# A two-layer GAT: expanded rows are summed on TensorE, and the running maximum and the weighing are rearranged

## The diff under test

- TensorE adds the gathered rows to the expanded target rows: two identity matmuls of 512 columns write a group's gathered rows into the two PSUM banks of `expd`, and the four one-hot matmuls accumulate on top. VectorE's add and its buffer go, and ScalarE's Relu reads PSUM. The expansion therefore waits for the gather.
- Slots with no edge gather an extra table row whose linear part is -1e30, so the mask and its addition to the scores go. Scores are stored in the order heads, slots.
- The constants of each chunk for the pass over the slots are put together once in the preparation, stored in DRAM, and loaded by one DMA for each chunk; four small TensorE operations and four ScalarE copies for each chunk go. The backward pass works with one scan instead of a scan and several corrections. ScalarE copies both sets of carries for the transposes, and takes a Relu before the factor's exponential.
- VectorE weighs three slots of a group, GpSimd one. The sums follow seven steps after the expansion instead of eight, and the chunk's operations stand at other places of the queues.

```diff
-LAG = 2 * WG
+LAG = 2 * WG - 1
+LINE = H * (K + 1) + P
...
-        tab_d = dram("gather_table", [NP, XW], FP32)
+        tab_d = dram("gather_table", [NP + 1, XW], FP32)
+        line_d = dram("chunk_lines", [NW, LINE], FP32)
...
+                    dve.tensor_reduce(LOWC, RST[:, :, 0:P], AX, ALU.min).then_inc(lows_ready, 1)
+                    link(dve.memset(LINES, -BIG))
+                    dve.memset(NO_EDGE[:, 0:D], 0.0)
+                    dve.memset(NO_EDGE[:, D:XW], -BIG).then_inc(edge_ready, 1)
+                    dve.wait_ge(turned, 1)
+                    link(dve.tensor_copy(NEAR, psum_off[0:NW, P:P + 1]))
+                    dve.tensor_copy(LINES[:, 0:H * (K + 1)].rearrange("p (h k) -> p h k", h=H)[:, :, 1:K + 1],
+                                    psum_off[0:NW, 0:P].rearrange("p (h k) -> p h k", h=H))
+                    dve.tensor_scalar(LINES[:, H * (K + 1):], iota_row[0:NW, :], NEAR, 0.0, ALU.add, ALU.is_equal).then_inc(lines_ready, 1)
...
-                                weigh(pool, a, 0, 2).then_inc(by_pool, 1)
+                                weigh(pool, a, 0, 1).then_inc(by_pool, 1)
...
                         def expand(q):
                             tiles = tiles_of(pe, 2 * q, 2)
+                            pe.wait_ge(gathered[q % RING], 64 * (q // RING + 1))
+                            if q >= 2:
+                                pe.wait_ge(relu_ready, 2 * (q - 1))
+                            for k in range(2):
+                                pe.matmul(expd[q % 2][:, k, :].rearrange("p (g n) -> p g n", g=2), ident[:, :], slots(q, 2 * k, 2 * k + 2)[:, :, 0:D],
+                                          start=True, stop=False)
                             pe.wait_ge(hot_t, q + 1)
-                            if q >= 2:
-                                pe.wait_ge(z_ready, q - 1)
                             for g in range(G):
                                 ins = pe.matmul(expd[q % 2][:, g // 2, (g % 2) * D:(g % 2 + 1) * D], OHT[:, q % 2, g * P:(g + 1) * P],
-                                                TARGET[:, bass.ds(tiles[g // 2], 1), :], start=True, stop=True)
+                                                TARGET[:, bass.ds(tiles[g // 2], 1), :], start=False, stop=(g % 2 == 1))
                             ins.then_inc(expanded, 1)
...
-                            u = t // WG - 1
-                            if 0 <= u < NW and t % WG == 0:
+                            u = chunk_at(t, WG)
+                            if u is not None:
+                                pe.wait_ge(scored, WG * u + groups(u))
                                 if u:
-                                    pe.wait_ge(handed, u)
-                                for k, row in enumerate((LOW_ROW, GAP_ROW, NEXT_ROW)):
-                                    pe.transpose(row, STATIC[:, k, u:u + 1], ident[:, :])
-                                pe.matmul(OPEN_ROW, STATIC[:, 3, u:u + 1], ident[:, 0:P].rearrange("p (h k) -> p h k", h=H)[:, :, 0],
-                                          start=True, stop=True).then_inc(statics, 1)
-                                pe.wait_ge(barred, u + 1)
-                                pe.transpose(BY_ROW, BARRED[:, :, :].rearrange("p h k -> p (h k)"), ident[:, :]).then_inc(by_row, 1)
-                            if 0 <= u < NW and t % WG == 1:
+                                    pe.wait_ge(shifted, 2 * u)
+                                pe.transpose(BY_ROW, SC[:, u % 2].rearrange("p h k -> p (h k)"), ident[:, :]).then_inc(by_row, 1)
+                            u = chunk_at(t, WG + 1)
+                            if u is not None:
                                 pe.wait_ge(ends_ready, u + 1)
-                                pe.transpose(LAST_ROW, FWD[:, P - 1:P], ident[:, :])
-                                pe.transpose(FIRST_ROW, BWD[:, 0:1], ident[:, :]).then_inc(in_rows, 1)
-                            if 0 <= u < NW and t % WG == 2:
-                                pe.wait_ge(carried, u + 1)
-                                pe.transpose(CARRIED[:, 0:1], LEFTS, ident[0:1, 0:1])
-                                pe.transpose(CARRIED[:, 1:2], RIGHTS, ident[0:1, 0:1])
-                                pe.wait_ge(drops, u + 1)
-                                pe.matmul(FACTOR, HOT[:, :], DROP, start=True, stop=True).then_inc(grow_ready, 1)
-                            if 0 <= u < NW and t % WG == 3:
-                                pe.wait_ge(maxima, u + 1)
-                                pe.transpose(FINAL, BWD[:, :], ident[:, :]).then_inc(final, 1)
+                                pe.transpose(by_head(LASTS)[:, :, 1:K + 1], FWD[:, P:P + 1], ident[:, :])
+                                pe.transpose(by_head(FIRSTS)[:, :, 1:K + 1], BWD[:, 0:1], ident[:, :]).then_inc(in_rows, 1)
                             a = t - LAG
                             if 0 <= a < NG:
                                 pe.wait_ge(hots, a + 1)
...
                                 for g in range(G):
                                     ins = pe.matmul(sums[g // 2][:, 0:RW], OH[:, a % 2, g, :], slots(a, g, g + 1)[:, 0, :], start=(g % 2 == 0), stop=(g % 2 == 1))
                                 ins.then_inc(summed, 1)
+                            if u is not None:
+                                pe.wait_ge(copied, u + 1)
+                                pe.transpose(CARRIED[:, 0:1], ENDS[:, 0:P], ident[0:1, 0:1])
+                                pe.transpose(CARRIED[:, 1:2], ENDS[:, P:2 * P], ident[0:1, 0:1])
+                                pe.matmul(FACTOR, LN[0:1, u % 2, KX:KX + P], DROP, start=True, stop=True).then_inc(grow_ready, 1)
+                            u = chunk_at(t, WG + 2)
+                            if u is not None:
+                                pe.wait_ge(maxima, u + 1)
+                                pe.transpose(FINAL, BWD[:, 0:P], ident[:, :]).then_inc(final, 1)
...
-                        def add(q):
-                            dve.wait_ge(gathered[q % RING], 64 * (q // RING + 1))
-                            dve.wait_ge(expanded, q + 1)
-                            if q >= 2:
-                                dve.wait_ge(relu_ready, 2 * (q - 1))
-                            dve.tensor_tensor(Zv[:, q % 2].rearrange("p k (g n) -> p k g n", g=2), expd[q % 2][:, :, :].rearrange("p k (g n) -> p k g n", g=2),
-                                              slots(q, 0, G)[:, :, 0:D].rearrange("p (k g) n -> p k g n", k=2), ALU.add).then_inc(z_ready, 1)
-
-                        def score(q):
+                        def product(q):
+                            if q == WG * (NW - 1):
+                                dve.memset(SC[:, (NW - 1) % 2, :, G * groups(NW - 1):], -BIG)
                             dve.wait_ge(relu_ready, 2 * q + 2)
                             TR = Tv[:, q % 2, :, :, 0:C]
                             dve.tensor_tensor(TR, TR, VEC[:, 2, :].rearrange("p (h c) -> p h c", h=H).unsqueeze(1).broadcast_to([P, G, H, C]),
                                               ALU.mult).then_inc(weighted, 1)
+
+                        def score(q):
+                            k = G * (q % WG)
                             dve.wait_ge(weighted, q + 1)
-                            at = G * H * (q % WG)
-                            dve.tensor_reduce(SC[:, q // WG % 2, at:at + G * H], T[:, q % 2, :].rearrange("p (g c) -> p g c", c=C + 1),
-                                              AX, ALU.add).then_inc(scored, 1)
-
-                        def bar(u):
-                            n = G * groups(u)
-                            dve.wait_ge(scored, WG * u + groups(u))
-                            if u:
-                                dve.wait_ge(shifted, 2 * u)
-                            dve.tensor_tensor(BARRED[:, :, 0:n], SC[:, u % 2, 0:n * H].rearrange("p (k h) -> p h k", h=H),
-                                              MASK[:, K * u:K * u + n].unsqueeze(1).broadcast_to([P, H, n]), ALU.add).then_inc(barred, 1)
+                            dve.tensor_reduce(SC[:, q // WG % 2, :, k:k + G].rearrange("p h k -> p k h"), Tv[:, q % 2], AX, ALU.add).then_inc(scored, 1)
 
                         def ends(u):
                             dve.wait_ge(by_row, u + 1)
                             if u:
                                 dve.wait_ge(final, u)
-                            dve.tensor_scalar(HOT[:, :], iota_row[0:1, :], NLOC[0:1, K * u:K * u + 1], 0.0, ALU.add, ALU.is_equal)
-                            link(dve.tensor_tensor_scan(FWD[:, :], RST[:, u, 0:P], BY_ROW, -BIG, ALU.add, ALU.max))
-                            dve.tensor_tensor_scan(BWD[:, ::-1], RST[:, u, 1:P + 1][:, ::-1], FWD[:, ::-1], -BIG, ALU.add, ALU.max).then_inc(ends_ready, 1)
+                            link(dve.tensor_tensor_scan(FWD[:, 1:P + 1], RST[:, u, 0:P], BY_ROW, -BIG, ALU.add, ALU.max))
```

(117 more changed lines are left out.)

106 lines of the change are left out of this document (52 added, 54 removed).

## What the kernel has to compute

```python
def _gatv2_layer(x, src, dst, Wl, Wr, att, b):
    n = x.shape[0]
    xl = (x @ Wl).reshape(n, H, C)
    xr = (x @ Wr).reshape(n, H, C)
    e = jax.nn.leaky_relu(xl[src] + xr[dst], NEG_SLOPE)
    score = jnp.einsum('ehc,hc->eh', e, att)
    smax = jax.ops.segment_max(score, dst, num_segments=n)
    ex = jnp.exp(score - smax[dst])
    denom = jax.ops.segment_sum(ex, dst, num_segments=n)
    alpha = ex / jnp.maximum(denom[dst], 1e-16)
    out = jax.ops.segment_sum(alpha[:, :, None] * xl[src], dst, num_segments=n)
    return out.reshape(n, H * C) + b
...
for Wl, Wr, att, b in ((Wl0, Wr0, att0, b0), (Wl1, Wr1, att1, b1)):
    tmp = _gatv2_layer(x, src, dst, Wl, Wr, att, b)
    x = x + jax.nn.gelu(tmp, approximate=False)
return x
...
edge_index = jnp.stack([src, dst])
x = _layernorm(x + _L0_gnn_ref(x, src, dst, edge_weight, L0_gnn_W, L0_gnn_b), axis=-1)
x = _layernorm(x + _L1_gnn_ref(edge_index, x, ...), axis=-1)
return x
```

## The kernel as it stood

| | before |
|---|---|
| median of 3 runs | 3183.73 us (3182.7 to 3184.38) |
| the profiled execution: its own time | 3180.84 us |
| its span in the profile | 3179.0 us |
| PE, PEld busy | 1889.2 us, 1398.0 us |
| DVE busy | 2060.5 us (65% of the span) |
| ACT busy | 1254.1 us |
| POOL busy | 1827.0 us (57%) |
| edge stage of the first GAT layer, stretch from 1210 to 1960 us | DVE busy 654.93 us of 750, POOL 554.52, PE 516.77, ACT 440.35 |

### Its profile

How to read it: one execution, slowest core, us unless ns; L and a number is a source line. 1 busy time by engine, 2 the same in 40 slices (tenths; PEclk the granted TensorE clock), 3 DMA queues, 4 the chain that set the end, 5 groups by cost and what they waited for, 6 DMA issues and landing times. The chain is left out here.

```text
span 3179.0 us, 30599 instructions
## 1 busy us (share of the span) xinstructions
PE 1889.2 (59%) x6768; PEld 1398.0 (44%) x6768; DVE 2060.5 (65%) x3765; ACT 1254.1 (39%) x2954; POOL 1827.0 (57%) x1707
## 2 busy tenths in 40 slices
PE   0045445444499967576777777636476767676750
PEld 0033333323377754355555555523355555555530
DVE  5531111111266547699999999867599999999957
ACT  0013222222100015466565656524466656665530
POOL 0336666666400024577778777543577777777715
PEclk9977666667799988788887888758688888888855
DMA  1123343333498613333333333311333333333412
GB/s 63 20 66 107 107 106 103 106 100 105 119 264 262 206 51 93 83 95 93 92 92 95 94 92 91 60 42 58 97 92 96 93 92 94 96 92 94 87 35 88
DMA packets 208684, 311.55 MB, mean 98 GB/s; under 512 B 33553, under 2 KB 167614, under 8 KB 208543
## 3 DMA queue, kind: packets, MB, share of 16 engines
q0 software_dynamic: 64512, 171.82, 20.0%
q1 hardware_dynamic: 144031, 138.16, 15.9%
HBM read 243.69 MB, written 72.63 MB: 100 GB/s over the span
## 5 line engine op out<-in xcount | busy, mean ns | idle before, releaser
L952 POOL DMA_INDIRECT gath<-gather_table,SRCI x880 | 997.0, 1133 | 258.8 <-issue 225.6
L1009 PE MATMUL p_sums<-gath,OH 128*128 128x272 f32 x1760 | 638.9, 523 | 437.6 <-DVE gath L933 414.9
L1009 PEld LDWEIGHTS p_sums<-gath,OH 128*128 128x128 f32 x1760 | 421.9, 251 | 578.1 <-issue 468.0
L525 POOL DMA_INDIRECT rows_by_src<-gath,node x440 | 430.9, 979 | 258.0 <-issue 130.8
L971 PE MATMUL p_expd<-node,OHT 128*128 x1760 | 486.6, 426 | 48.6 <-ACT OHT L1139 27.8
L501 PE MATMUL p_expd<-X,OHT 128*128 x880 | 309.0, 519 | 330.5 <-ACT gath L514 171.4
L971 PEld LDWEIGHTS p_expd<-node,OHT 128*128 128x128 f32 x1760 | 393.1, 224 | 136.5 <-issue 56.2
L501 PEld LDWEIGHTS p_expd<-X,OHT 128*128 128x128 f32 x880 | 222.3, 262 | 416.9 <-issue 375.1
L1145 ACT ACTIVATE work<-work 128x1024 f32<-128x1024 f32 x220 | 231.5, 1052 | 345.8 <-DVE work L1027 334.7
L933 POOL TENSOR_TENSOR gath<-gath 128x512 f32<-128x512 f32 x220 | 233.8, 1065 | 229.6 <-ACT gath L1172 227.0
L514 ACT ACTIVATE gath<-p_expd,node 128x256 f32<-128x256 f32 x440 | 171.2, 477 | 466.8 <-remote 300.5
(11 more groups left out here) (238 smaller groups left out, 2166.9 us busy)
## 6 DMA issues: line engine op xcount, KB each, us to landing
gath<-rows_by_src SPq DMA_DIRECT2D x122, 514.0 KB
LBC<-local_rows SPq DMA_DIRECT2D x330, 128.0 KB
gath<-gather_table,SRCI POOLq DMA_INDIRECT x880
rows_by_src<-gath,node POOLq DMA_INDIRECT x440
gather_table<-gath SPq DMA_DIRECT2D x50, 132.0 KB, 1.7
node<-gather_table SPq DMA_DIRECT2D x10, 640.0 KB
x<-X SPq DMA_DIRECT2D x5, 640.0 KB
gath<-x SPq DMA_DIRECT2D x1, 3200.0 KB
```

Of the source, the lines that this page charges most:

```text
L525: pool.indirect_dma_start(sup_d[:, :], bass.IndirectOffsetOnAxis(POSI[:, i:i + 1], 0), U[:, q % 4, g, :], None, bounds_check=EP - 1, oob_i ...
L952: pool.indirect_dma_start(ROWS[:, i % (RING * G), 0:XW], None, tab_d[:, :], bass.IndirectOffsetOnAxis(SRCI[:, i:i + 1], 0)).then_inc(gathe ...
L1009: ins = pe.matmul(sums[g // 2][:, 0:RW], OH[:, a % 2, g, :], slots(a, g, g + 1)[:, 0, :], start=(g % 2 == 0), stop=(g % 2 == 1))
```

## Expected

TensorE and GpSimd, both near 6.2 us a step, were to replace VectorE as the limit; with waits 6.55 us, 0.6 less than before, over 220 steps 130 us: 3183.7 - 130 gives 3053 us, range 2965 to 3150.

## Measured

New time over old: 1.0809, so slower.

The changed kernel takes 3437.79 us (median of 8 runs, 3432.6 to 3451.45); the kernel before, timed beside it, 3183.16 us. The ratio is 1.0809, with a 95% interval of 1.0792 to 1.0826: slower by 8%. The profiled execution has a span of 3438.0 us. Beside the later runs the kernel before took 3194.8 and 3194.9 us, so gains between runs are given by their ratios to it.

The account below looks back on a forecast made before the run.

Parts of the forecast that it names:

- What VectorE is relieved of: Edge stage of both GAT layers: add (1.215 us a step) and small operations (0.4) go; VectorE falls from 6.55 to 5.35 us.
- one term too large: VectorE's added weighing in the edge stage: half a weighing more, 0.43 us a step.
- What TensorE and GpSimd need: Edge stage, per step: TensorE 6.2 us with 1.9 more for identity matmuls, at full clock; GpSimd 6.1 us, down from 6.6.
- GpSimd's half weighing: Edge stage: half of GpSimd's weighing goes, saving 0.53 us a step.
- A limit near 6.2 us: Edge-stage step: the limit passes from VectorE to TensorE and GpSimd, both near 6.2 us.
- Waits between them will add something; I take 6.55 us: Edge-stage step: waits between three engines close in load bring it to 6.55 us, 0.6 less than before.
- The other side: Lower TensorE clock at waits, in-order waits for running maximum: 6.2 us become 7.3, kernel near 3215 us; slower 0.13.
- A fuller TensorE was to wait less and hold the clock better: TensorE in the edge stage: granted clock was 0.85; with more work it should wait less and hold its clock better.

## Review

### Why the prediction was wrong

The forecast was 3053 us, faster by 4%; the measured time is 3437.79 us, slower by 8%.

**The main cause of the outcome.** The change put two waits into the in-order queues, once in every chunk of four steps, and TensorE pays for both by standing still, and then, after each of the long waits and after some of the short ones, by running at half its clock. The first is on SyncE: the load of a chunk's constants, with a wait for the carries of the chunk two earlier, stands ahead of the chunk's loads of local rows. These come late, ScalarE's one-hots with them, and TensorE waited 4.12 us for its sums and then took 3.99 us for them instead of 2.07. With that load and its wait moved behind the chunk's loads of local rows, and nothing else, the kernel took 3240.6 us (1.0152 of the kernel before, where the change had made it 1.0809).

The second is on VectorE: the pass over the slots waits for TensorE's transposes of the same step, ahead of the weighing and the addition that TensorE's sums need (2.48 us a chunk). In the kernel before, it came a step after these transposes. With that pass moved behind the weighing and the addition alone, the kernel took 3282.3 us (1.0263). With both moved it took 3094.0 us, 3.3% faster than before (ratio 0.9671, 0.9646 to 0.9696), so that moving the two gives back 11.4 points of the ratio, more than the loss of 8.1. The change also has the sums follow seven steps after the expansion instead of eight; what that alone costs was not tried. With eight steps a wait in SyncE's queue costs time too: put alone into the kernel before, it made that kernel 2.8% slower.

**What VectorE is relieved of: right, with one term too large.** I had VectorE's work of 6.55 us a step falling to 5.35. In the stretch read after, VectorE is busy 179.47 us in 36 steps, 4.99 us. Weighing a third slot cost 0.08 us a step instead of the 0.43 that I took by proportion: 947 ns for three slots, 867 for two. The 867 ns are a mean of two kinds, which the kernel before shows side by side:

```profile
2509.61 0.69 DVE L933 TENSOR_TENSOR gath<-gath 128x512 f32<-128x512 f32 x1
...
2517.11 1.06 POOL L933 TENSOR_TENSOR gath<-gath 128x512 f32<-128x512 f32 x1
...
2517.28 1.46 DVE L933 TENSOR_TENSOR gath<-gath 128x512 f32<-128x512 f32 x1
```

Between 2500 and 2800 us 32 of VectorE's 42 weighings took 0.69 us and ten took 1.11 to 1.47; each of the ten overlapped a weighing on GpSimd, by 0.55 to 0.91 us, and none of the 32 did. After the change all 36 took 0.94 or 0.95 us, and none overlapped by more than 0.04 us. Against 0.69 us a third slot costs 0.25, and the ten long weighings that went away paid for most of it. The rows point to GpSimd's weighing as the cause of the long ones; no run tried it by itself.

**What TensorE and GpSimd need: right, within a tenth.** I had TensorE's work at 6.2 us a step and GpSimd's at 6.1. TensorE's 235.43 us in 36 steps are 6.54 us, at a granted clock of 0.88. With both waits gone, TensorE is busy 260.10 us in 45 steps at a clock of 1.00, 5.8 us. GpSimd then needs 6.66 us a step and fills 299.1 of 300 us: its gathers took 1243 ns on average in place of 1143. GpSimd's half weighing saved less than the 0.53 us that I took: 812 ns were left of 1057 in the changed kernel, and 645 with both waits moved. The 812 are a mean of 27 that took 0.62 to 0.64 us and nine of 1.36 or 1.37, each of the nine beside VectorE's multiplication by the attention vector. A limit near 6.2 us was therefore half a microsecond too low for GpSimd. Why the gathers grew longer was not tried.

**"Waits between them will add something; I take 6.55 us": the step that failed.** The step was 8.33 us. I took the waits as a small extra over the fullest engine, 0.35 us a step over TensorE's 6.2, without following where the change put its waits in each queue. TensorE stood idle for 1.79 us a step (300 less 235.43, over 36) beside its 6.54 of work. The wait on SyncE appears nowhere in the prediction. Yet the changed lines of SyncE's queue, which the diff as printed does not show, held it: a wait for something that VectorE does at about the time when ScalarE needs the rows that are queued behind it. Once both were moved the step was 6.66 us, and the kernel's 3094.0 us lie within the range of 2965 to 3150: the sum was nearly right for a kernel without the two waits, and wrong for this one. That it is so near is in part luck: what then filled the step was GpSimd's own 6.66 us, which I had at 6.1, and not TensorE's work, which I had at 6.2 and which was 5.8, with some waits.

The Trainium skill, in "DMA: Bandwidth & Descriptors", section "Anatomy of one DMA — SWDGE (gpsimd) path", which describes DMAs issued by GpSimd, says of DMA engines that they do not wait on semaphores, and that any such wait is made by the sequencer which issues the DMA, before it is sent off. The trace agrees, for DMAs issued by SyncE: VectorE's copy of the carries ended at 2724.43 us, the constants were issued at 2724.46, and the loads of local rows, which did not depend on the carries at all, at 2724.74.

**The other side: named, and priced too low.** I saw that in-order waits for the running maximum with a falling clock could make it slower, and gave that 3215 us, with the granted clock at 0.85, and "slower" a chance of 0.13. The clock was 0.88, about as before, but idle time beside the work was not in that price: 6.2 us at a clock of 0.85 make 7.3 a step with no wait at all, and TensorE stood idle for 1.79 us of its 8.33. Before the change it had stood idle for 2.10 us a step (300 less 212.00, over 42) beside 5.05 of work, while VectorE, busy 275.04 us of 300, was the fullest. The change gave TensorE 1.5 us more of work a step and took only 0.3 of its idle time away; that is the 1.19 us by which the step grew. That its added work is the loss by itself does not hold: with the identity matmuls left out and both waits kept the kernel took 3360.3 us, 5.2% slower than before, and TensorE waited 76.1 us of a 300-us stretch for ScalarE's one-hots where it had waited 41.5.

**A fuller TensorE was to wait less and hold the clock better: hardly so here, and so without the waits.** Its idle time fell only from 2.10 to 1.79 us a step, and the granted clock rose from 0.85 to 0.88 in the stretches read. In the 4 us after the 4.12-us wait the granted clock was 0.50, which is 1.2 GHz of 2.4. The Trainium skill, in "TensorE: Matmul & The Clock Gate", section "What's actually happening", says that the clock has these two levels and that recent activity of the engine picks between them; the trace agrees, with 1.00 ahead of the idle time and 0.50 behind it. After a wait of 2.48 us ten us earlier it stayed at 1.00, and of nine such waits five were followed by a lower clock. With both waits moved TensorE stood idle for 0.89 us a step (300 less 260.10, over 45), and the stretch of 300 us was granted 1.00. How much of each wait's price is idle time and how much is the clock was not separated.

### What to carry to other kernels

When a change moves work off the fullest engine, the next limit need not be the next fullest engine; here it was two waits in queues that had held slack before: for every new or moved wait, read what stands behind it in its in-order queue, who needs that, and at which step of the pipeline. A load with a wait of its own belongs behind the loads that others need soon, and a round trip between two engines within one step belongs behind what the partner is waiting for. Here two such moves, with the same operations, were worth 11.4 points of the ratio to the kernel before (1.0809 to 0.9671), and turned a loss of 8% into a gain of 3%.

### What the runs showed of the hardware that was not expected

- A wait in SyncE's queue, with no DMA of its own, made the kernel before 2.8% slower (ratio 1.0282): ScalarE waited 83.6 us of 300, in 10 waits, for loads behind it, where it had waited for none in a stretch as long, although the local rows have four buffers. In the changed kernel all four loads of a chunk go out in one burst of 1.75 us behind the wait.
- With SyncE's load and its wait moved alone, a wait of 2.47 us was followed by 4 us at a granted clock of 0.50, in which the identity matmuls took 3.73 us instead of 1.88. Of ten waits of that length six were followed by longer sums and four were not; with VectorE's pass moved as well, 23 waits of 1.58 to 1.72 us left the clock at 1.00.
- VectorE's weighing of two slots took 0.69 us in 32 cases of 42 and 1.11 to 1.47 us in the ten that overlapped a weighing on GpSimd; one of three slots, after the change, took 0.94 or 0.95 us. With both waits moved, one weighing of three slots overlapped GpSimd's by 0.83 us and took 1.43 us.
